# A two-layer retention block with a side FFN: earlier loads, a split first root, zeros on TensorE and new instruction orders

**Trace summary.** The page is one execution under the profiler, slowest core; times in us unless marked ns, Lnnn a source line. Parts: engine busy times, 40 slices in busy tenths (PEclk is TensorE's granted clock), DMA queues, the critical chain, the costliest instruction groups (busy, mean ns, idle before and its releaser), DMA issues.

```text
span 197.8 us, 8524 instructions
## 1 busy us (share of the span) xinstructions
PE 185.4 (94%) x3572; PEld 158.1 (80%) x3572; DVE 152.6 (77%) x451; ACT 108.3 (55%) x309; POOL 118.8 (60%) x144
## 2 busy tenths in 40 slices
PE   7586899989989999999999999999999999999994
PEld 7475777767979877788889778979897787979984
DVE  1559999879999998979987798786775997484420
ACT  1336676626747775555477536835485445643450
POOL 5419197967718789687773179817649463817300
PEclk9879999999999999999999999999999999999999
DMA  6998000000000000001000000010001000010000
GB/s 112 262 306 169 11 0 5 3 3 3 2 3 2 3 3 3 3 3 31 4 5 27 3 7 0 0 33 0 0 7 33 3 0 3 3 30 28 4 27 27
DMA packets 14205, 5.79 MB, mean 29 GB/s; under 512 B 6724, under 2 KB 13656, under 8 KB 14168
## 3 DMA queue, kind: packets, MB, share of 16 engines
q1 hardware_dynamic: 10904, 4.99, 9.8%
q10 hardware_dynamic: 3264, 0.26, 1.2%
HBM read 4.21 MB, written 1.05 MB: 27 GB/s over the span
## 4 chain that ended last, share of the span: by engine, by line
PE 81%; DVE 9%; issue 3%; ACT 2%; DMA 2%; SPq 1%; DVEq 0%; ACTq 0%
PE X L1150 35%; PE X L1153 14%; PE SC L1150 7%; PE SC L1227 4%; PE X L1238 4%; PE X L1202 3%; PE X L1215 3%; PE SC L1153 3%; PE X L1242 2%; PE X L1258 2%; DVE nrm L696 2%; PE X L1176 2%; DMA vrow<-in_L_attn_ffn_b 2%; DVE rcos L727 1%; PE X L1286 1%
## 5 line engine op out<-in xcount | busy, mean ns | idle before, releaser
L571 POOL TENSOR_TENSOR grs<-gsum,half 128x16 f32<-128x16 f32 x16 | 46.5, 2907 | 14.3 <-DVE gsum L769 14.0
L342 ACT ACTIVATE hT<-X,vcol 128x256 f32<-128x256 f32 x64 | 26.9, 473 | 9.9 <-PE X L1150 5.0
L565 POOL TENSOR_TENSOR qk<-rcos,rsin 128x512 f32<-128x512 f32 x16 | 20.5, 1278 | 11.4 <-DVE rsin L735 11.4
L1150 PE MATMUL X<-w,hT 128*128 128x128 f32 x200 | 25.5, 276 | 0.0
L1150 PEld LDWEIGHTS X<-w,hT 128*128 128x128 f32 x200 | 23.9, 192 | 0.2
L754 DVE TENSOR_TENSOR sc<-SC,msk 128x512 f32<-128x512 f32 x32 | 21.1, 682 | 3.8 <-PE SC L1227 3.7
L545 POOL TENSOR_TENSOR ve<-mv,eps 128x2 f32<-128x2 f32 x24 | 5.2, 215 | 31.3 <-DVE mv L691 31.1
L1150 PE MATMUL X<-y2T,w 128*128 128x256 f32 x80 | 20.2, 383 | 0.0
L1150 PEld LDWEIGHTS SC<-wqkv,xT 128*128 128x128 f32 x144 | 18.5, 203 | 0.9 <-issue 0.6
L1150 PE MATMUL SC<-wqkv,xT 128*128 128x128 f32 x144 | 18.9, 287 | 0.2 <-issue 0.2
L547 POOL TENSOR_TENSOR rs<-ve,half 128x2 f32<-128x2 f32 x24 | 17.2, 719 | 1.9
(11 more groups left out here) (93 smaller groups left out, 429.5 us busy)
## 6 DMA issues: line engine op xcount, KB each, us to landing
w<-in_L_attn_ffn_w SPq DMA_DIRECT2D x4, 256.0 KB, 4.5
out<-xall SPq DMA_DIRECT2D x8, 128.0 KB, 2.0
xall<-in_L_attn_X SPq DMA_DIRECT2D x4, 128.0 KB, 3.7
rot<-in_rotation SPq DMA_DIRECT2D x2, 256.0 KB, 3.8
xall<-in_L_attn_X SPq DMA_DIRECT2D x1, 512.0 KB, 5.4
msk<-in_masks SPq DMA_DIRECT2D x1, 193.0 KB, 3.5
qint<-in_L_ffn_w_gate SPq DMA_DIRECT2D x1, 192.0 KB, 4.4
qint<-in_L_ffn_w_up SPq DMA_DIRECT2D x1, 192.0 KB, 4.5
```

The costliest lines, as they stand in the source:

```text
L342: h = nc.scalar.activation(hT[u % BUF][:, f, :], X[FFN_IN[k][u]][:, r * S:(r + 1) * S], ACT.Silu, bias=col(B1 + s * NF + f))
L565: nc.gpsimd.tensor_tensor(qk[u % BUF][:, :, :], rcos[u % BIG][:, :, :], rsin[u % BIG][:, :, :], ALU.add).then_inc(qk_ready, 1)
L571: nc.gpsimd.tensor_tensor(grs[u % BUF][:, :], gsum[u % BUF][:, :], half[:, :], ALU.pow).then_inc(grstd_ready, 1)
L1150: return mm(out_, lhsT, rhs, **how)
```

**Timings so far.**

| | before |
|---|---|
| time, median of 3 runs | 200.55 us (199.75 to 200.67) |
| the profiled execution: its time, its span | 199.65 us, 197.8 us |
| TensorE busy | 185.4 us (94%) |
| VectorE busy | 152.6 us (77%) |
| GpSimd busy | 118.8 us (60%) |
| ScalarE busy | 108.3 us (55%) |
| granted TensorE clock, mean | 0.991 |

**Computes.**

```python
xn = layernorm(x)                          # x: 8 x 256 x 128, f32; no weights
X = xn
for i in range(2):                         # two retention layers, 8 heads of 16
    Xn = layernorm(X) * ln1_w[i] + ln1_b[i]
    Q, K, V = Xn @ WQ[i], Xn @ WK[i], Xn @ WV[i]
    Q, K = rotate(Q), rotate(K)            # xpos tables
    Y = ((Q @ K.T) * decay_mask) @ V       # per head
    Y = groupnorm(Y) * gn_w[i] + gn_b[i]
    Y = (silu(Xn @ WG[i]) * Y) @ WO[i] + X
    Yn = layernorm(Y) * ln2_w[i] + ln2_b[i]
    X = silu(Yn @ ffn_w1[i] + ffn_b1[i]) @ ffn_w2[i] + ffn_b2[i] + Y
wg, wu, wd = (w * (1 / 127) for w in (w_gate, w_up, w_down))      # int32 weights
out = x + X + (silu(xn @ wg.T) * (xn @ wu.T)) @ wd.T
```

**Patch.** The loads are issued in another order. The norm vectors and the FFN bias are loaded straight into columns (strided, four bytes at a time), and the masks come in two parts, the identity first. The turn of the vectors on TensorE and the copy on VectorE fall away. The first layer's root is split: `lead_root` gives the root that the first retention layer needs, from one operation and a power on 2 columns, and `input_root` gives the other root later. TensorE multiplies zeros 13 times and, between the first turn and the first projection, 4 times more; the first gate moves behind the second projection. All engines get new lists of steps, the PSUM banks are assigned anew, and the lines that issue column steps go from 49 to 31.

```diff
-UNITS = [(0, 0), (0, 1), (0, 2), (0, 3), (1, 0), (0, 4), (1, 1), (0, 5), (1, 2), (0, 6), (1, 3), (0, 7), (1, 4), (1, 5), (1, 6), (1, 7)]
+UNITS = [(0, 0), (0, 1), (0, 2), (0, 3), (1, 0), (0, 4), (1, 1), (0, 5), (0, 6), (1, 2), (0, 7), (1, 3), (1, 4), (1, 5), (1, 6), (1, 7)]
...
+            def vector(v, k):
+                return sp.dma_start(vcol[:, k:k + L], v.rearrange("l d -> d l"), allow_slow_non_contiguous=True)
+
             sp.dma_start(rows_of(xall, 0), rows_of(x_v, 0)).then_inc(ld_x[0], 16)
-            sp.dma_start(msk[:, :], masks).then_inc(ld_msk, 16)
-            for v, row in ((ln1_w, LN1W), (ln1_b, LN1B), (ln2_w, LN2W), (ln2_b, LN2B), (gn_w, GNW), (gn_b, GNB)):
-                sp.dma_start(vrow[row:row + L, :], v).then_inc(ld_vec, 16)
-            sp.dma_start(vrow[B1:B1 + L * NF, :], ffn_b1.rearrange("l (n p) -> (l n) p", p=P)).then_inc(ld_vec, 16)
+            sp.dma_start(msk[:, 0:CAUSAL], masks[:, 0:CAUSAL]).then_inc(ld_ident, 16)
+            vector(ln1_w, LN1W).then_inc(ld_ln1, 16)
+            vector(ln1_b, LN1B).then_inc(ld_ln1, 16)
             sp.dma_start(rows_of(xall, 1), rows_of(x_v, 1)).then_inc(ld_x[1], 16)
             sp.dma_start(rot[:, 0, :, :], rot_v[:, 0, :, :]).then_inc(ld_cos, 16)
             sp.dma_start(rot[:, 1, :, :], rot_v[:, 1, :, :]).then_inc(ld_sin, 16)
-            sp.dma_start(rows_of(xall, 2), rows_of(x_v, 2)).then_inc(ld_x[2], 16)
             for k, W in enumerate((w_gate, w_up)):
                 sp.dma_start(qint[k][:, :, :], W.rearrange("(n p) d -> p n d", p=P)).then_inc(ld_q[k], 16)
+            sp.dma_start(rows_of(xall, 2), rows_of(x_v, 2)).then_inc(ld_x[2], 16)
+            sp.dma_start(msk[:, CAUSAL:], masks[:, CAUSAL:]).then_inc(ld_msk, 16)
             sp.dma_start(rows_of(xall, 3), rows_of(x_v, 3)).then_inc(ld_x[3], 16)
+            for v, k in ((gn_w, GNW), (gn_b, GNB), (ln2_w, LN2W), (ln2_b, LN2B)):
+                vector(v, k).then_inc(ld_vec, 16)
+            sp.dma_start(vcol[:, B1:B1 + L * NF], ffn_b1.rearrange("l (n p) -> p (l n)", p=P),
+                         allow_slow_non_contiguous=True).then_inc(ld_vec, 16)
...
-            def input_roots(j):
+            def lead_root(j):
                 need(ln_mv[0], j + 1)
-                nc.gpsimd.tensor_tensor(vv[:, j, :, :], mv[0][:, j, :, 1:2].broadcast_to([P, T, 2]), grow[:, :, :],
-                                        ALU.mult).then_inc(ln_grown, 1)
-                need(ln_grown, j + 1)
-                nc.gpsimd.tensor_tensor(ve0[:, j, :, :], vv[:, j, :, :], eps0[:, :, :], ALU.add).then_inc(ln_eps[0], 1)
+                nc.gpsimd.tensor_scalar(ve0[:, j, :, 1], mv[0][:, j, :, 1], 1.0 + EPS, EPS * EPS, ALU.mult, ALU.add).then_inc(lead_eps, 1)
+                need(lead_eps, j + 1)
+                nc.gpsimd.tensor_tensor(rs0[:, j, :, 1], ve0[:, j, :, 1], half[:, 0:T], ALU.pow).then_inc(lead_rstd, 1)
+
+            def input_root(j):
+                need(ln_mv[0], j + 1)
+                nc.gpsimd.tensor_tensor(ve0[:, j, :, 0], mv[0][:, j, :, 1], eps[:, :], ALU.add).then_inc(ln_eps[0], 1)
                 need(ln_eps[0], j + 1)
-                nc.gpsimd.tensor_tensor(rs0[:, j, :, :], ve0[:, j, :, :], half[:, 0:2 * T].rearrange("p (t a) -> p t a", a=2),
-                                        ALU.pow).then_inc(ln_rstd[0], 1)
+                nc.gpsimd.tensor_tensor(rs0[:, j, :, 0], ve0[:, j, :, 0], half[:, 0:T], ALU.pow).then_inc(ln_rstd[0], 1)
...
             nc.vector.memset(pe_warm[:, :], 0.0).then_inc(warm_ready, 1)
             input_stats(0)
             ln1_norm(0)
-            vec_out()
             input_stats(1)
             centre_values(0)
-            input_norm(0)
             ln1_norm(1)
             rotate_cos(0)
-            side_weight_scale(0)
             rotate_sin(0)
             input_stats(2)
-            input_stats(3)
-            side_weight_scale(1)
+            side_weight_scale(0)
             rotate_cos(1)
             rotate_sin(1)
-            input_norm(1)
-            input_stats(4)
+            input_stats(3)
...
-            warm_up(11)
-            vec_turn()
-            warm_up(1)
+            warm_up(13)
             x_turn(0)
-            project_gate(0)
+            warm_up(4)
             project(0, 0)
             project(0, 1)
-            pe.wait_ge(xT_ready, 1)
             x_turn(1)
-            pe.wait_ge(vec_ready, 1)
-            side_weight_turn(0)
-            side_turn(0)
             project(1, 0)
             project(1, 1)
             pe.wait_ge(xT_ready, 2)
             qk_turn(0)
-            pe.wait_ge(snT_ready, 1)
-            side_weight_turn(1)
-            pe.wait_ge(g_ready, 1)
+            side_weight_turn(0)
+            project_gate(0)
             state(0)
...
```

More of the change, by code:

```diff
@@ L370, in _ @@
             values(1)
+            gate(0)
+            side_weight_out(0)
+            qk_evacuate(1)
+            y_square(0)
+            x_affine(2)
+            gate(1)
+            side_input(0)
+            x_affine(3)
+            y_square(1)
             side_weight_out(1)
[L372 to L375, removed]
+            gate(2)
+            side_silu(0, 0)
+            side_silu(0, 1)
+            y_affine(0)
             values(2)
-            side_input(1)
[L378 to L392, removed]
+            side_silu(0, 2)
+            ffn_silu(0, 0)
+            values(3)
+            ffn_silu(0, 1)
+            qk_evacuate(2)
+            side_weight_out(2)
+            gate(3)
+            qk_evacuate(3)
+            x_affine(4)
+            y_square(2)
+            x_affine(5)
+            side_input(1)
+            gate(4)
             y_square(3)
             y_affine(1)
-            side_silu(1, 0)
[L396 to L405, removed]
+            values(4)
+            ffn_silu(1, 0)
+            ffn_silu(1, 1)
+            gate(5)
+            values(5)
+            qk_evacuate(4)
+            side_silu(1, 0)
+            qk_evacuate(5)
             side_silu(1, 1)
+            side_silu(1, 2)
             x_affine(6)
@@ L409, in _ @@
             x_affine(7)
+            side_input(2)
+            y_square(5)
+            side_silu(2, 0)
+            y_affine(2)
+            values(6)
+            x_affine(8)
             ffn_silu(2, 0)
-            qk_evacuate(5)
             ffn_silu(2, 1)
+            values(7)
+            qk_evacuate(6)
+            gate(6)
+            gate(7)
+            qk_evacuate(7)
+            side_silu(2, 1)
+            gate(8)
             y_affine(3)
-            values(6)
-            values(7)
@@ L431, in _ @@
             qk_evacuate(8)
-            x_affine(9)
+            values(9)
             y_square(7)
-            side_silu(2, 0)
+            gate(9)
+            qk_evacuate(9)
+            side_silu(2, 2)
             y_affine(5)
-            x_affine(10)
+            side_silu(3, 0)
+            y_square(8)
+            side_silu(3, 1)
+            gate(10)
             ffn_silu(5, 0)
+            y_square(9)
+            x_affine(11)
+            side_silu(3, 2)
+            y_affine(6)
             ffn_silu(5, 1)
-            y_square(8)
@@ L440, in _ @@
-            gate(8)
-            y_affine(6)
-            x_affine(11)
+            values(10)
             ffn_silu(6, 0)
+            side_input(4)
+            y_affine(7)
             ffn_silu(6, 1)
[L445 to L448, removed]
+            values(11)
+            ffn_silu(7, 0)
             qk_evacuate(10)
[L450 to L453, removed]
+            side_silu(4, 0)
@@ L454, in _ @@
+            qk_evacuate(11)
+            ffn_silu(7, 1)
             x_affine(12)
-            ffn_silu(7, 0)
-            y_square(9)
-            side_silu(3, 0)
             y_square(10)
-            ffn_silu(7, 1)
+            side_input(5)
+            side_silu(4, 1)
             y_affine(8)
-            values(11)
-            side_input(4)
-            gate(10)
+            gate(11)
+            x_affine(13)
+            side_silu(4, 2)
+            y_square(11)
             ffn_silu(8, 0)
+            values(12)
@@ L465, in _ @@
             ffn_silu(8, 1)
-            side_silu(3, 1)
-            values(12)
-            qk_evacuate(11)
+            side_input(6)
+            y_affine(9)
             qk_evacuate(12)
[L470 to L473, removed]
+            side_silu(5, 0)
+            values(13)
+            gate(12)
             ffn_silu(9, 0)
-            side_input(5)
+            qk_evacuate(13)
             ffn_silu(9, 1)
-            gate(11)
+            side_silu(5, 1)
@@ L478, in _ @@
+            y_square(12)
+            x_affine(14)
+            side_silu(5, 2)
             y_affine(10)
-            gate(12)
             ffn_silu(10, 0)
+            side_silu(6, 0)
+            ffn_silu(10, 1)
             gate(13)
[L482 to L486, removed]
+            side_silu(6, 1)
+            qk_evacuate(14)
+            values(14)
+            side_silu(6, 2)
             y_affine(11)
```

(353 more changed lines are left out.)

1027 lines of the change are left out of this document (382 added, 645 removed).

**Outcome.** The edit saved 0.78% of the run time.

The changed kernel takes 197.64 us (median of 20 executions, 196.68 to 198.78), the kernel before 199.87 us in the same comparison (20, 197.42 to 202.84). The ratio is 0.9922 with a 95% interval of [0.9895, 0.9948], about 1.56 us. The medians differ by more than the ratio because the ratio leaves out executions over 1.5% above the fastest of their own kernel, and the kernel before, whose executions spread over 5 us, has 6 of those among its 20. The profiled execution has a span of 196.7 us (197.8 us before); it took 198.44 us, which is above the median.

The account below looks back on a forecast made before the run. TensorE was taken to set the time, with the gain to be won at the start: about 2.5 us there plus 0.3 us of later idle time, so 200.55 - 2.8 = 197.7 us, range 195.0 to 201.0.

Parts of the forecast that it names:

- The turn at about 6.7 us, the projection at 8.4 us and 1.15 us shorter: Start: input's first turn 0.6 us sooner, first projection 1.4 us sooner and, at the upper clock level, 1.15 us shorter.
- The vectors land before the first affine step: Start: the strided vector loads should land before the first affine step; no size given.
- The zeros hold the clock up: Start: if zero instructions hold the clock at the upper level, the first projection takes 1.15 us less than 2.65 us.
- Column steps are neutral: First-FFN steps: 1.01 us whole, 1.03 us by columns, so fewer column steps should neither win nor lose much.
- 2.5 us from the start and 0.3 us more: Start: about 2.5 us from earlier, faster projection; 0.3 us from idle time after 9.8 us, with the gate later and cheaper.
- The new lists may feed TensorE worse in the long stretch: Long stretch: 2% more idle costs 3 us, late vectors lose the start's gain; about 202 us; chance of slower 0.16.
- little was to be had there: Between 40 and 190 us: TensorE busy 147.17 of 150.00 us, so only 2.83 us of idle time to be had.

**Why the prediction was right in direction and too large in size.**

**The main cause.** Neither the new start nor the new lists pay alone. With the new start under the old lists the ratio was 0.9988 [0.9954, 1.0021] (median 198.86 us), with the new lists under the old start 1.001 [0.9966, 1.0053] (201.02 us), with both 0.9922 [0.9895, 0.9948] (197.64 us). So the gain is that of the new start under lists that keep it. Where the lead goes can be followed in four profiled executions: the retention products of masked scores (`sc`) and values (`vpad`), first and last unit. First the lists of before, with the old and with the new start:

```profile
21.41 0.65 PE L1238 MATMUL X<-sc,vpad 128*32 128x64 f32 x32 [0.27 <-issue]
18.64 0.65 PE L1240 MATMUL X<-sc,vpad 128*32 128x64 f32 x32 [0.27 <-issue]
...
175.90 0.63 PE L1238 MATMUL X<-sc,vpad 128*32 128x64 f32 x32
174.60 0.63 PE L1240 MATMUL X<-sc,vpad 128*32 128x64 f32 x32
```

Then the new lists, with the old and with the new start:

```profile
20.35 0.65 PE L1240 MATMUL X<-sc,vpad 128*32 128x64 f32 x32 [0.20 <-issue]
18.06 0.65 PE L1240 MATMUL X<-sc,vpad 128*32 128x64 f32 x32 [0.20 <-issue]
...
174.12 0.66 PE L1240 MATMUL X<-sc,vpad 128*32 128x64 f32 x32
172.21 0.66 PE L1240 MATMUL X<-sc,vpad 128*32 128x64 f32 x32
```

Under the lists of before the new start leads by 2.8 us at the first unit and by 1.3 us at the last; under the new lists by 2.3 and 1.9 us. The spans differ by 1.3 us (197.8 and 196.5) and by 1.9 us (198.6 and 196.7). Each is a single execution. Which of the changes that came with the lists (the orders, the PSUM banks, the column lines) keeps the lead was not tried.

What in the start makes the lead is known in part only. With the new lists kept, putting the old start back costs 3.4 us of median (197.64 to 201.02 us). When zero products were added to that old start, so that its first gate and projection ran at the full clock, the new lists took 199.05 us. By these medians, which come from three separate comparisons, 2.0 us are the pace of TensorE and 1.4 us the rest of the start: vectors that need no turn, the shorter root, the gate behind the projections and the loads' order. The ratios to the kernel before put it otherwise (1.001 without and 1.0017 with the added zeros), so this split is not shown. Which part of the rest counts most was not tried.

**The pace in the old start.** Two waits of TensorE in the kernel before (last bracket), and two windows behind them (clock third from the right):

```profile
6.85 0.21 PE L1165 MATMUL X<-msk,vrow 20*128 20x20 f32 x1 [1.04 <-DMA vrow<-in_L_attn_ffn_b]
...
8.76 1.22 PE L1150 MATMUL X<-xT,wg 128*128 128x256 f32 x2 [1.07 <-ACT xT L289]
```

```profile
9.00:10.00 1.00, 1.00 (x4) 0.82 (x5) 0.53 (x3) 0.00 (x0) 0.59 (x1) 0.50 1.04 305
...
11.00:12.00 1.00, 1.00 (x7) 1.00 (x6) 0.00 (x0) 0.00 (x0) 0.00 (x0) 0.50 1.13 329
```

TensorE had idled 1.04 us for the vectors and 1.07 us for the affine step; then the clock fell to its lower level (0.50 granted), and the first projection took 2.65 us; the second, at 1.00, took 1.50 us. The Trainium skill ("TensorE: Matmul & The Clock Gate", What's actually happening) lists two states, half and full rate, as those that one sees; the 2.65 and 1.50 us of like projections agree, as do zero products 0.21 and 0.11 us apart. Over 74 executions of the kernel before on three chips (a 75th, of 308.62 us, is left out) the median was 197.9 us at a mean granted clock of 0.998 or more (21 of them), 200.0 us at about 0.99 (29), 200.6 us at 0.98 (11) and 201.8 us at 0.974 (13). All 20 executions of the changed kernel were at 0.999 or more. The spread goes with the zeros: the kernel before spreads over 5 us, and with zeros added over 2.6 us; the changed kernel spreads over 2 us, and with only 9 or 6 zero products over 5.4 and 4.1 us. That in the kernel before the recorded clock and the time go together is shown. That the recorded clock alone sets the time is not: in the changed kernel with fewer zeros the times did not follow it, and the record has nothing on the first microseconds.

**Step by step.**
- The turn at about 6.7 us, the projection at 8.4 us and 1.15 us shorter: measured 6.74 us, 8.44 us and 1.05 us. Right in the profiled execution. The zero products set the turn there, as forecast, for the forecast reckoned them at the lower pace at which they ran; in an execution of the same start in which the pace rose at 4.13 us the turn started at 5.84 us.
- The vectors land before the first affine step: right; that step waited for the turn of the input.
- The zeros hold the clock up (a condition in the forecast): the first projection ran at the upper pace, but the 4 zeros in front of it were not what kept it there. Without them the projection still took 1.58 us and the kernel 197.54 us. With only 9 in front of the turn and none behind, it took 2.90 us.
- Column steps are neutral: wrong. With all 31 lines that issue them issued whole, the changed kernel took 199.86 us, 2.2 us more, and TensorE was busy for 2.3 us longer without its zero products (182.9 against 180.6 us). In their own time the forms are nearly alike (1.02 us whole, 1.07 us by columns). The one seam to the retention steps that was compared, which work in 32-column tiles, fits: 1.33 us from retention step to retention step became 1.54 us. The Trainium skill ("TensorEngine Tiling (Array Packing)", Key Properties) says that a change of tiling mode drains TensorE; the 0.21 us agree, though no run isolates the drain. The change has 18 fewer such lines than before; at 2.2/31 us each, an estimate, it gives back 1.3 us. The busy time fits: 179.0 us without the zero products with the new start under the lists of before, 180.6 us in the changed kernel.
- 2.5 us from the start and 0.3 us more: this is the term that was mis-sized. 2.8 us were forecast, 1.56 us by the ratio (2.2 us by the medians) came. The forecast carried the lead of the start to the end undiminished, without a step for the stretch behind it. The idle time behind 9.8 us, from which the 0.3 us should come, did not shrink (2.63 us up to 20 us before, 2.81 us after). The new start under the old lists brought the second projection 2.9 us forward and the end only 1.4 us of median. The new lists lose little of the lead, but they have the longer work of the step above.
- The new lists may feed TensorE worse in the long stretch: the reverse. Between 40 and 190 us the idle time fell from 2.83 to 0.46 us. The forecast held that little was to be had there; most of it was had, though less idle time alone is no gain, as the whole steps show (0.20 us of idle time and 2.2 us slower).
- 197.7 us forecast, 197.64 us measured: that it is so close is luck. The forecast took 2.8 us from 200.55 us, the median of 3 executions; from the 199.87 us of 20 the same sum gives 197.1 us. The base was 0.7 us too high and the gain 0.6 us too large by the medians.

**What to carry to other kernels.**

A lead at the start has to be followed into the stretch behind it: compare when the same step starts in both traces, early and late, and undo the start and the lists each on its own, since neither may pay alone. Two forms of a step that take the same time in a table of groups can still differ at the seam to their neighbours. If a kernel's executions spread, list their mean granted clock beside their times before looking for anything else, and check it against the duration of a known group, for a printed 1.00 may only mean that nothing was recorded.

**What the runs showed of the hardware.**

A printed clock of 1.00 can hide a slow TensorE. With 6 zero products in front, twelve-instruction projections took 2.90 and 2.93 us at a printed 1.00, where others take 1.50 to 1.60 us. The trace of that execution has no clock entry. In the changed kernel the first entry stands at 7.23 us, where the zero products pass from 0.21 to 0.11 us apart, and the view prints 1.00 ahead of it as well.

Two steps of VectorE took several times as long beside adds of GpSimd. The timeline of VectorE in the changed kernel, then of GpSimd:

```profile
32.68 1.31 DVE L849 TENSOR_TENSOR wqkv<-wqkv,vmean 128x128 f32<-128x128 f32 x1
...
34.97 1.88 DVE L706 TENSOR_SCALAR lin<-xall,mv,rs_ 128x128 f32<-128x128 f32 x2
```

```profile
32.58 1.26 POOL L567 TENSOR_TENSOR qk<-rcos,rsin 128x512 f32<-128x512 f32 x1
...
34.80 1.27 POOL L567 TENSOR_TENSOR qk<-rcos,rsin 128x512 f32<-128x512 f32 x1
```

Beside no such add, the same pair of scalings takes 0.59 us (at 17.87 us of the same trace) and the same centring 0.29 us (at 7.49 us). The Trainium skill ("GPSIMD Engine Reference", Specifications) says that GpSimd shares its SBUF interfaces with VectorE; these rows agree. The two meetings lengthen VectorE's steps by 2.3 us within 5 us, in the stretch from 20 to 40 us in which TensorE is busy for 18.07 us (18.88 us before). That they cost the kernel time is not shown, for no run took them away.

The vectors in four-byte pieces landed 3.1 to 4.3 us after their issue, about as soon as the 128 KB loads of the input beside them (4.1 us in the median).
